# Query parts written once to the scratch, routed rows that carry their gate, and gathers that add into the x ring

## The chip, the cores and the metric

The kernel runs on one core of one Trainium2 chip. The metric is the device time of one execution in microseconds (us). The engines are PE (TensorE), PEld (its weight loads), DVE (VectorE), ACT (ScalarE), POOL (GpSimd) and SP (SyncE); SP computes nothing here and issues transfers. Sixteen DMA engines move the data.

## The reference

Four stages follow each other on x, 64 batches of 128 tokens with 128 features, in float32:

```python
x = x + _L0_xattn_ref(_layernorm(x, axis=-1), fside_BxSxS_0, ctx_1024, ctx_1024, L0_xattn_Wq, ...)
x = x + _L0_ffn_ref(_layernorm(x, axis=-1), L0_ffn_wqkv, L0_ffn_w1, L0_ffn_w2)
x = x + _L1_xattn_ref(_layernorm(x, axis=-1), ctx_1024, ctx_1024, L1_xattn_W_q, ...)
x = x + _L1_ffn_ref(_layernorm(x, axis=-1), L1_ffn_Wg, L1_ffn_bg, L1_ffn_W1, L1_ffn_W2)
```

Layer 0's attention has 16 heads of 8 features and 128 + 120 keys (a projected side input, and the context as it is); layer 1's has 120 keys from the context. `_L0_ffn_ref` is a mixture of 8 experts: each token goes to its best two, each expert computes `silu(x w1a) * (x w1g)` times w2, and the two results are weighted with `scores`, a softmax over the two logits, and added. `_L1_ffn_ref` is a small mixture of low-rank experts and stays as it is.

## The kernel before

**Stages.** `encoder` runs four: `attention_layer` for layer 0 (0 to about 562 us) with the router of the experts inside it (`Router`), `expert_tiles` (to about 948 us), `attention_layer` for layer 1 (to about 1340 us), and `adapter_layer`. The work of a stage goes by groups of four batches (GB = 4), 16 groups (NG). A step g of an attention layer does the scores, exponents and values of group g, the row maxima of group g + 1, and prepares group g + 2: its queries and keys are projected, split, sent through memory and loaded again. All engines' orders are written out by hand: a step has 8 units, a table `jobs` says which small job stands in which unit, and `INPUT_STAGES` and `ROUTE_STAGES` say between which of DVE's row maxima the layernorm and router pieces stand.

**The query path.** To keep float32 accuracy on bfloat16 matmuls, each query (and key) is written as a sum of three bfloat16 parts. ACT takes the projection out of PSUM (L511), POOL makes parts two and three (`split`, L395 to L401), and SP writes them to a scratch in HBM and loads them as stacks of rows, `stack_q` and `stack_k`. In a stack of keys the three parts a row group needs are the three different ones; in a stack of queries each part is needed three times. `write_q` (L329) therefore writes all three parts three times over, and `load_q` (L339) loads three times 24 rows of 8 KB each from a contiguous piece:

```python
for k in range(NPART):
    sp.dma_start(q_scr[p, pr, :, k].rearrange("a d h b s -> (d h) a (b s)"), ...)
...
    sp.dma_start(q_st[p][a:TERM_TOP:ROW_STEP, pr].rearrange("r h b s -> r (h b s)"),
                 q_scr[p, pr, a].rearrange("c d h b s -> (c d) (h b s)"))
```

pr is the half of the group (two batches each). In SP's step for group g stand, in layer 1: `write_q` of both halves, `write_k` of both, the wait for `k_written`, `load_k` and `load_q` of half 0, the store of the group before, `load_x`, `load_src`, and, once the scores of g are done (`free(1)`), `load_k` and `load_q` of half 1. In layer 0 `write_k` stands ahead of `write_q`. Half 0 is awaited by PE's row-maximum matmuls (`max_tile`, L836) at the start of the next step, half 1 in its middle.

**The experts.** In layer 0 `Router` normalises the layer's output again (POOL, `normalise`, L1020), works out two slots and two gates per token (DVE, `form_slots`, L1089), keeps the gates in `gates_all`, and POOL scatters the normalised rows of 512 bytes to their slots in `routed_in` (`scatter`, L1193, 8 indirect transfers per group). `expert_tiles` loads 136 tiles of 128 routed rows, runs each through its expert and stores it in `routed_out`; DVE takes the result out of PSUM with a copy (L1427). In layer 1 POOL gathers the two results of each token into `y_t` (`gather`, L408, 8 indirect transfers per group, three of them ahead of the split of the keys and five after the deviation), and DVE adds them, times their gates, to `base_t`, the stored x (`add_expert`, L633, 8 SCALAR_TENSOR_TENSOR per group at L643), before it takes the statistics (L649) and normalises (L666).

Of the kernel before, what the change touches and what calls it, by code (L numbers as in the profile page):

```python
# [15 lines left out]
E = 8  # L16
# [68 lines left out]
def attention_layer(nc, x_in, x_out, side_t_in, ctx_in, ctx_t_in, layer, consts, route, stacks, ys=None, expert_w=None):  # L85
# [82 lines left out]
    with ExitStack() as c:  # L168
# [31 lines left out]
        if not first:  # L200
            base_t = two(lambda p: sb(f"base{p}", [S, GB, D]))
            y_t = two(lambda p: sb(f"y{p}", [S, GB, TOP, D]))
            part_sum = sb("part_sum", [S, GB, D])

# [12 lines left out]
        if not first:  # L217
            gathered = [two(lambda p: sem(f"gathered{p}{k}")) for k in range(TOP)]
            first_added, summed = sem("first_added"), sem("summed")
# [44 lines left out]
        def _(sp):  # L264
            def load_x(gl):
                q = gl.par
                if first:
                    emptied(sp, gl + -NX, "OP")
                    sp.dma_start(x_t[gl.n % NX][:], x_in[gl.n]).then_inc(x_loaded[q], 16)
                else:  # L270
                    wait(sp, summed, gl.n - 1)
                    sp.dma_start(base_t[q][:], x_in[gl.n]).then_inc(x_loaded[q], 16)
# [31 lines left out]
            def step(g):  # L304
# [34 lines left out]
                def load_q(pr):  # L339
                    wait_apart(sp, q_written[pr], (g2.n + 1) * 16 * NPART, passed)  # L340
# [33 lines left out]
                if g4.exists:  # L374
                    load_x(g4)
# [13 lines left out]
        def _(pool):  # L389
# [18 lines left out]
            def gather(g4, first_one, last_one):  # L408
# [3 lines left out]
                if first_one == 0:  # L412
                    wait(pool, summed, g4.n - 1)
                for b, k in [(b, k) for k in range(TOP) for b in range(GB)][first_one:last_one]:
                    nc.gpsimd.indirect_dma_start(  # L415
                        out=y_t[g4.par][:, b, k], out_offset=None, in_=ys,
                        in_offset=bass.IndirectOffsetOnAxis(ap=route.slots_all[:, g4.n, b, k:k + 1], axis=0),
                    ).then_inc(gathered[k][g4.par], 16)

            def step(g):  # L420
# [45 lines left out]
                else:  # L466
# [4 lines left out]
                    gather(g + 4, 0, 3)  # L471
# [10 lines left out]
                    gather(g + 4, 3, GB * TOP)  # L482
# [6 lines left out]
            if first:  # L489
                fill_rest(0)  # L490
                pool.wait_ge(route.consts_loaded, 48)
# [5 lines left out]
        def _(act):  # L497
            def evac(g, k, job):
# [6 lines left out]
                if name == "QP":  # L505

                    wait(act, q_split, gj.n)
                    for pr in range(2):
                        wait(act, q_written[pr], gj.n * 16 * NPART)
# [72 lines left out]
        def _(dve):  # L582
# [50 lines left out]
            def add_expert(g3, part):  # L633

                q, (k, half) = g3.par, divmod(part, 2)
                if part == 0:
                    wait_apart(dve, x_loaded[q], (g3.pair + 1) * 16, passed)
                if half == 0:
                    wait_apart(dve, gathered[k][q], (g3.pair + 1) * GB * 16, passed)
                if part == 2:  # L640
                    dve.wait_ge(first_added, g3.n + 1)
                for b in range(2 * half, 2 * half + 2):
                    last = nc.vector.scalar_tensor_tensor(  # L643
                        (x_t[g3.n % NX] if k else part_sum)[:, b], y_t[q][:, b, k], route.gates_all[:, g3.n, b, k:k + 1],
                        (part_sum if k else base_t[q])[:, b], ALU.mult, ALU.add)
                if half == 1:
                    last.then_inc(summed if k else first_added, 1)

            def statistics(g3, part):  # L649
                if part == 0 and first:  # L650
# [1068 lines left out]
```

## Time and profile before

| | |
|---|---|
| median of 3 runs | 1575.35 us (1573.17 to 1576.34) |
| the profiled execution | 1575.79 us, its span 1574.1 us |
| PE busy | 1350.4 us, 86% of the span |
| DVE busy | 1147.3 us, 73% |
| ACT busy | 873.9 us, 56% |
| POOL busy | 856.8 us, 54% |
| the main queue of SP | 164752 packets, 209.27 MB, 43.4% of 16 engines |
| HBM | 148.13 MB read, 86.77 MB written |

The profile comes from one execution. Busy time says how long an engine's instructions ran; issuing, waiting and semaphores aren't in it. A DMA share is the mean busy share of the core's 16 DMA engines, 1.00 when all of them work; it counts the time that each packet took, so that it can read a little above 1. The 1.7 us between span and time lie around the execution.

### The profile page before, as it was taken

To read this page: it belongs to the slowest core of one execution; us is meant where nothing else is said; L and a number is where in the kernel's file an instruction comes from. 1 tells how busy PE (TensorE), PEld (TensorE's weight loads), DVE (VectorE), ACT (ScalarE), POOL (GpSimd) and SP (SyncE) were. 2 spreads that over 40 slices of the span, in tenths; PEclk is the share of its full clock that TensorE was granted. 3 is DMA by queue.
4 is the path that set the end of the run, shared out by engine and by line. 5 is a ranking of instruction groups with operands and counts; after the bars stand their busy time and mean duration, and the time that the engine had idled before them with its cause. 6 is when DMAs were issued, how large, how long until landed. Compare 5 with 4: busy or idle time off the path is not lost. (4 is left out here: it accounts for less than half of the span.)

```text
span 1574.1 us, 46689 instructions
## 1 busy us (share of the span) xinstructions
PE 1350.4 (86%) x16824; PEld 1114.2 (71%) x16824; DVE 1147.3 (73%) x3522; ACT 873.9 (56%) x1636; POOL 856.8 (54%) x1062
## 2 busy tenths in 40 slices
PE   1699999999999994799999962789888888769998
PEld 0377777777777873799999961567666667647677
DVE  5678988989888974465454444889988888457776
ACT  1267777776777762566666631356555555524444
POOL 4356887788877645344444446667666663022221
PEclk9699999999999996899999985799999899969999
DMA  6667777767776504122222225767677676022121
GB/s 180 200 180 214 219 223 227 220 192 237 220 214 219 189 30 171 59 63 65 62 65 63 64 64 150 215 207 224 205 221 224 198 231 182 34 68 74 67 77 52
DMA packets 183656, 238.89 MB, mean 152 GB/s; under 512 B 39312, under 2 KB 148880, under 8 KB 176272
## 3 DMA queue, kind: packets, MB, share of 16 engines
q1 hardware_dynamic: 164752, 209.27, 43.4%
q0 software_dynamic: 12544, 25.72, 5.3%
q8 instruction: 132, 2.16, 0.6%
q10 hardware_dynamic: 6144, 1.06, 0.4%
q14 instruction: 84, 0.69, 0.1%
HBM read 148.13 MB, written 86.77 MB: 149 GB/s over the span
## 5 line engine op out<-in xcount | busy, mean ns | idle before, releaser
L689 DVE TENSOR_REDUCE L_neg_max<-L_ps_mx 128x2 f32<-128x496 f32 (+1 forms) x768 | 493.9, 660 | 112.1 <-PE L_ps_mx L836 105.9
L551 ACT ACTIVATE L_p<-L_ps_sc 120x512 f32<-120x512 f32 (+1 forms) x768 | 420.0, 599 | 249.8 <-PE L_ps_sc L823 245.3
L836 PE MATMUL L_ps_mx<-stack_k,stack_q 118*128 118x248 bf16 (+1 forms) x2048 | 302.1, 252 | 78.9 <-DMA stack_q<-L_q_rows 38.4
L823 PE MATMUL L_ps_sc<-stack_q,stack_k 122*120 122x128 bf16 (+1 forms) x3072 | 302.6, 223 | 12.9 <-DMA stack_q<-L_mT 12.0
L823 PEld LDWEIGHTS L_ps_sc<-stack_q,stack_k 122*120 122x120 bf16 (+1 forms) x3072 | 242.0, 124 | 75.0 <-issue 35.0
L836 PEld LDWEIGHTS L_ps_mx<-stack_k,stack_q 118*128 118x128 bf16 x2048 | 149.2, 101 | 133.5 <-DMA stack_q<-L_q_rows 44.7
L856 PE MATMUL L_ps_o<-L_p,L_v 120*9 120x128 f32 (+1 forms) x6144 | 221.5, 277 | 2.5 <-ACT L_o_sb L578 2.0
L1419 DVE TENSOR_TENSOR M_hT<-M_act_a,M_ps_g 128x384 f32<-128x384 f32 x136 | 75.4, 554 | 134.8 <-ACT M_act_a L1379 129.1
L856 PEld LDWEIGHTS L_ps_o<-L_p,L_v 120*9 120x9 f32 (+1 forms) x6144 | 144.7, 91 | 39.2 <-issue 23.3
L1327 POOL COPY M_w<-stack_q 128x384 f32 x136 | 69.6, 512 | 151.5 <-PE M_ps_y L1360 146.1
L1197 POOL DMA_INDIRECT routed_in<-R_xn,R_slot x128 | 127.5, 996 | 42.1 <-issue 35.3
L415 POOL DMA_INDIRECT L_y<-routed_out,route_slots_all x128 | 125.3, 979 | 40.3 <-issue 33.3
L1374 ACT COPY M_w<-stack_k 128x768 f32 x136 | 113.1, 833 | 53.1 <-PE M_ps_g L1351 37.0
L1351 PE MATMUL M_ps_a<-M_xT,M_w 128*128 128x128 f32 x816 | 114.4, 277 | 0.0
L1351 PE MATMUL M_ps_g<-M_xT,M_w 128*128 128x128 f32 x816 | 114.1, 277 | 0.0
L1360 PE MATMUL M_ps_y<-M_w,M_hT 128*128 128x128 f32 x816 | 113.5, 276 | 0.0
L1379 ACT ACTIVATE M_act_a<-M_ps_a 128x384 f32<-128x384 f32 x136 | 66.7, 490 | 73.7 <-PE M_ps_a L1351 73.6
L1351 PEld LDWEIGHTS M_ps_a<-M_xT,M_w 128*128 128x128 f32 x816 | 102.7, 193 | 0.3 <-DVE M_xT L1413 0.3
L1351 PEld LDWEIGHTS M_ps_g<-M_xT,M_w 128*128 128x128 f32 x816 | 102.8, 193 | 0.0
L1360 PEld LDWEIGHTS M_ps_y<-M_w,M_hT 128*128 128x128 f32 x816 | 102.1, 192 | 0.2 <-DVE M_hT L1419 0.2
L395 POOL TENSOR_TENSOR L_rem<-L_kf,L_k_parts_sb 128x512 f32<-128x512 f32 (+1 forms) x30 | 34.0, 1134 | 114.6 <-ACT L_k_parts_sb L516 77.3
L578 ACT COPY L_o_sb<-L_ps_o 128x512 f32<-128x512 f32 x128 | 75.4, 589 | 15.7 <-issue 7.3
(194 smaller groups left out, 2412.1 us busy)
## 6 DMA issues: line engine op xcount, KB each, us to landing
L_q_rows<-L_q_parts_sb SPq DMA_DIRECT2D x192, 192.0 KB, 3.6
stack_q<-L_q_rows SPq DMA_DIRECT2D x192, 192.0 KB
stack_k<-L_k_rows SPq DMA_DIRECT2D x96, 372.0 KB
stack_k<-L_k_rows SPq DMA_DIRECT2D x96, 180.0 KB
L_k_rows<-L_k_parts_sb SPq DMA_DIRECT2D x32, 372.0 KB, 4.4
M_x<-routed_in SPq DMA_DIRECT2D x136, 64.0 KB
routed_out<-M_y POOLq DMA_DIRECT2D x136, 64.0 KB
x<-L_out SPq DMA_DIRECT2D x32, 256.0 KB, 5.4
```

Of the source, the lines that this page charges most:

```text
L415: nc.gpsimd.indirect_dma_start(out=y_t[g4.par][:, b, k], out_offset=None, in_=ys, in_offset=bass.IndirectOffsetOnAxis(ap=route.slots_all[: ...
L551: nc.scalar.activation(p_t[t][u % 2][:, quarter * 4 * S:(quarter + 1) * 4 * S], ps_sc[n % NSC][0:KEYS[t], :], ACT.Exp).then_inc(sc_read, 1)
L578: nc.scalar.copy(o_sb[:], ps_o[:]).then_inc(o_read, 1)
L689: nc.vector.tensor_reduce(neg_max[:, b, kk * HPB:(kk + 1) * HPB], v, AX.X, ALU.max, negate=True).then_inc(max_read, 1)
L823: last = mm(ps_sc[n % NSC][0:KEYS[t], j * S:(j + 1) * S], k_st[p][:, b // 2, h, b % 2, k0:k0 + KEYS[t]], q_st[p][:, b // 2, h, b % 2], sta ...
L836: last = mm(ps_mx[i % NMX][:, j * NK:(j + 1) * NK], q_st[p][0:TERM_TOP, b // 2, h, b % 2], k_st[p][0:TERM_TOP, b // 2, h, b % 2], start=Tr ...
L856: last = mm(ps_o[r:r + DH + 1, col:col + S], v_t[t][p][:, b, h, :], p_t[t][u % 2][:, j * S:(j + 1) * S], start=(t == 0), stop=(t == NT - 1))
L1197: self.nc.gpsimd.indirect_dma_start(out=self.route.xs, out_offset=bass.IndirectOffsetOnAxis(ap=self.slot[g.par][:, b, k:k + 1], axis=0), i ...
L1351: last = nc.tensor.matmul(out[:, k * S:(k + 1) * S], w1[th % NW][:, half + k * 128:half + (k + 1) * 128], xT[p][:], start=True, stop=True)
L1360: last = nc.tensor.matmul(ps_y[p][:, 0:D], hT[p][:, k * S:(k + 1) * S], w2[ty % NW][:, k * D:(k + 1) * D], start=(k == 0), stop=(k == FC - 1))
L1374: nc.scalar.copy(w1[tw % NW][:], w1_all[:, bass.ds(e_w * W1, W1)]).then_inc(w1_ready, 1)
L1419: nc.vector.tensor_tensor(hT[p][:], act_a[p][:], ps_g[p][:, 0:FC * S], ALU.mult).then_inc(hT_ready, 1)
```

## The change

1. The scratch for queries loses the dimension of the copies. `write_q` writes each part once: one transfer per half instead of three. `load_q` still loads three times 24 rows; its source now has an outer dimension of three with step 0 over 8 rows, so that the same 8 rows are read three times.
2. A routed row has 132 floats instead of 128 (ROW); float 129 is the token's gate for that expert. `Router.normalise` therefore makes two copies of each normalised group, one for each of its two experts, and `form_slots` writes the gates into them. The gate array goes.
3. `expert_tiles` loads 528-byte rows into a ring of six instead of four tiles, released by the result's evacuation instead of the transpose, and DVE's copy of the result out of PSUM becomes a multiplication by the row's gate.
4. In layer 1 `add_expert`, `base_t`, `y_t` and `part_sum` go. SP loads the stored x directly into a ring of seven x tiles, one group earlier, and POOL's gathers add into it (`compute_op=ALU.add`). The gathers of the first expert (four) wait for the load of x, those of the second (four) for the first ones. The statistics stand one unit earlier and wait for the second gathers.

```diff
-    q_scr = nc.dram_tensor(tag + "q_rows", (2, 2, NPART, NPART, DH, H, 2, S), BF16, kind="Internal").ap()
+    q_scr = nc.dram_tensor(tag + "q_rows", (2, 2, NPART, DH, H, 2, S), BF16, kind="Internal").ap()
...
-    NX = 6 if first else 5
+    NX = 6 if first else 7
...
+                emptied(sp, gl + -NX, "OP")
+                if not first:
+                    wait(sp, gathered[0][q], gl.pair * GB * 16)
+                sp.dma_start(x_t[gl.n % NX][:], x_in[gl.n]).then_inc(x_loaded[q], 16)
...
                 def write_q(pr):
-                    for k in range(NPART):
-                        sp.dma_start(q_scr[p, pr, :, k].rearrange("a d h b s -> (d h) a (b s)"),
-                                     q_parts[:, :, 2 * pr:2 * pr + 2].rearrange("r a b s -> r a (b s)")).then_inc(q_written[pr], 16)
+                    sp.dma_start(q_scr[p, pr].rearrange("a d h b s -> (d h) a (b s)"),
+                                 q_parts[:, :, 2 * pr:2 * pr + 2].rearrange("r a b s -> r a (b s)")).then_inc(q_written[pr], 16)
...
                     for a in range(NPART):
                         sp.dma_start(q_st[p][a:TERM_TOP:ROW_STEP, pr].rearrange("r h b s -> r (h b s)"),
-                                     q_scr[p, pr, a].rearrange("c d h b s -> (c d) (h b s)")).then_inc(st_loaded[p][pr], 16)
+                                     q_scr[p, pr, a].rearrange("d h b s -> d (h b s)").unsqueeze(0).to_broadcast([NPART, DH, 2 * H * S])).then_inc(st_loaded[p][pr], 16)
...
                 if first_one == 0:
-                    wait(pool, summed, g4.n - 1)
+                    pool.wait_ge(x_loaded[g4.par], (g4.pair + 1) * 16)
+                else:
+                    pool.wait_ge(gathered[0][g4.par], (g4.pair + 1) * GB * 16)
                 for b, k in [(b, k) for k in range(TOP) for b in range(GB)][first_one:last_one]:
                     nc.gpsimd.indirect_dma_start(
-                        out=y_t[g4.par][:, b, k], out_offset=None, in_=ys,
+                        out=x_t[g4.n % NX][:, b], out_offset=None, in_=ys,
                         in_offset=bass.IndirectOffsetOnAxis(ap=route.slots_all[:, g4.n, b, k:k + 1], axis=0),
-                    ).then_inc(gathered[k][g4.par], 16)
+                        compute_op=ALU.add).then_inc(gathered[k][g4.par], 16)
...
-                    gather(g + 4, 0, 3)
+                    gather(g + 4, 0, GB)
...
-                    gather(g + 4, 3, GB * TOP)
+                    gather(g + 4, GB, GB * TOP)
...
-                INPUT_STAGES = {
-                    (0, 1): (add_expert, 0), (1, 1): (add_expert, 1), (2, 0): (add_expert, 2),
-                    (2, 1): (add_expert, 3), (3, 0): (statistics, 0), (3, 1): (statistics, 1),
-                    (4, 0): (statistics, 2), (5, 1): (normalise, 0), (6, 0): (normalise, 1),}
+                INPUT_STAGES = {(2, 0): (statistics, 0), (2, 1): (statistics, 1), (3, 0): (statistics, 2),
+                                (5, 1): (normalise, 0), (6, 0): (normalise, 1)}
...
+ROW = D + 4
...
-        for b in range(GB):
-            last = vec.tensor_scalar(self.xn[g.par][:, b], self.out_t[g.par][:, b], self.mv[:, b, 0:1],
-                                     self.rstd[:, b:b + 1], ALU.subtract, ALU.mult)
+        for k in range(TOP):
+            for b in range(GB):
+                last = vec.tensor_scalar(self.xn[g.par][:, k, b, 0:D], self.out_t[g.par][:, b], self.mv[:, b, 0:1],
+                                         self.rstd[:, b:b + 1], ALU.subtract, ALU.mult)
...
+            v.tensor_copy(self.xn[g.par][:, 0, :, D], self.g0[:])
+            v.tensor_tensor(self.xn[g.par][:, 1, :, D], self.e2[:], self.g0[:], ALU.mult)
             v.tensor_copy(self.slot[g.par][:], self.slot_f[:]).then_inc(self.slot_ready, 1)
...
-                    wait(sp, x_turned, tl - NX + 1)
+                    wait(sp, y_ready, tl - NX + 1)
...
-                    nc.vector.tensor_copy(y_t[ty % NX][:], ps_y[p][:, 0:D]).then_inc(y_ready, 1)
+                    nc.vector.tensor_scalar(y_t[ty % NY][:], ps_y[p][:, 0:D], x_t[ty % NX][:, D:D + 1], None,
+                                            ALU.mult).then_inc(y_ready, 1)
```

SP's queue in a step of layer 1, before (the first number after the names is the destination's partitions, "x6" that six equal ones follow each other):

```order
L331 DMA L_q_rows<-L_q_parts_sb 128x3x256 x6
L326 DMA L_k_rows<-L_k_parts_sb 128x3x240 x2
L336 DMA stack_k<-L_k_rows 24x3840 x3
L342 DMA stack_q<-L_q_rows 24x4096 x3
L347 DMA x<-L_out 128x512
L272 DMA L_base<-x 128x512
L285 DMA L_srcT<-in_ctx_t 128x480
L336 DMA stack_k<-L_k_rows 24x3840 x3
L342 DMA stack_q<-L_q_rows 24x4096 x3
```

and with the change:

```order
L322 DMA L_q_rows<-L_q_parts_sb 128x3x256 x2
L318 DMA L_k_rows<-L_k_parts_sb 128x3x240 x2
L327 DMA stack_k<-L_k_rows 24x3840 x3
L333 DMA stack_q<-L_q_rows 24x1x4096 x3
L338 DMA x<-L_out 128x512
L264 DMA L_x<-x 128x512
L277 DMA L_srcT<-in_ctx_t 128x480
L327 DMA stack_k<-L_k_rows 24x3840 x3
L333 DMA stack_q<-L_q_rows 24x1x4096 x3
```

Four writes go; the loads keep their number, order and size, and have an access with one more dimension.

POOL in a step of layer 1, from the gathers ahead of the keys' split to the addition of the bias, before:

```order
L415 DMA L_y<-routed_out,route_slots_all 128x128 x3
L395 TENSOR_TENSOR L_rem<-L_kf,L_k_parts_sb 128x4x120
L399 CAST L_k_parts_sb<-L_rem 128x480
L401 TENSOR_TENSOR L_k_parts_sb<-L_rem,L_k_parts_sb 128x480
L479 TENSOR_SCALAR L_rstd<-L_mv 128x4
L481 TENSOR_TENSOR L_rstd<-L_rstd,C_half_neg 128x4
L415 DMA L_y<-routed_out,route_slots_all 128x128 x5
L487 TENSOR_TENSOR L_x<-L_x,C_bias_bc 128x512
```

and with the change:

```order
L411 DMA L_x<-routed_out,route_slots_all 128x128 x4
L389 TENSOR_TENSOR L_rem<-L_kf,L_k_parts_sb 128x4x120
L393 CAST L_k_parts_sb<-L_rem 128x480
L395 TENSOR_TENSOR L_k_parts_sb<-L_rem,L_k_parts_sb 128x480
L475 TENSOR_SCALAR L_rstd<-L_mv 128x4
L477 TENSOR_TENSOR L_rstd<-L_rstd,C_half_neg 128x4
L411 DMA L_x<-routed_out,route_slots_all 128x128 x4
L483 TENSOR_TENSOR L_x<-L_x,C_bias_bc 128x512
```

One gather moved ahead of the split, and all of them now write to x.

## Rows read from the trace of the kernel before

**Rows 1.** Windows by stage: us, busy us of each engine (instructions), clock, DMA share, GB/s.

```profile
core 0: us, PE busy (x) PEld busy (x) DVE busy (x) ACT busy (x) POOL busy (x), PEclk, DMA share, GB/s
0.00:562.00 562.00, 499.52 (x7654) 390.77 (x7655) 475.67 (x1407) 360.70 (x735) 389.61 (x429) 0.98 0.69 206
562.00:948.00 386.00, 331.92 (x3255) 323.94 (x3251) 196.88 (x627) 211.30 (x339) 183.96 (x322) 0.92 0.22 72
948.00:1340.00 392.00, 316.24 (x4352) 244.94 (x4353) 322.37 (x792) 200.40 (x379) 243.28 (x258) 0.89 0.68 207
```

**Rows 2.** Window of eight steps of layer 0 (third to tenth).

```profile
122.10:389.20 267.10, 259.01 (x4156) 208.73 (x4154) 239.50 (x759) 193.59 (x398) 206.78 (x225) 1.00 0.72 218
```

**Rows 3.** Window of ten steps of layer 1.

```profile
1028.10:1270.70 242.60, 210.10 (x3022) 166.09 (x3021) 213.40 (x521) 136.85 (x261) 160.64 (x170) 0.94 0.70 214
```

**Rows 4.** Groups of instructions: busy us, mean ns | idle before us <-releasers.

```profile
L415 POOL DMA_INDIRECT L_y<-routed_out,route_slots_all x128 | 125.3, 979 | 40.3 <-issue 33.3 <-POOLq L42 5.2 <-ACT L_k_parts_sb L516 0.3
...
L1025 POOL TENSOR_SCALAR R_xn<-L_out,R_mv,R_rstd 128x128 f32<-128x128 f32 x60 | 46.9, 791 | 1.6
...
L643 DVE SCALAR_TENSOR_TENSOR L_x<-L_y,route_gates_all,L_part_sum 128x128 f32<-128x128 f32 x64 | 38.5, 645 | 3.0 <-DMA L_y<-routed_out,route_slots_all 2.9
...
L643 DVE SCALAR_TENSOR_TENSOR L_part_sum<-L_y,route_gates_all,L_base 128x128 f32<-128x128 f32 x64 | 31.9, 541 | 0.0
```

**Rows 5.** Timeline around 1080 us: start, us, instructions [idle before <-releaser].

```profile
1079.10 2.55 DVE L643 SCALAR_TENSOR_TENSOR L_x<-L_y,route_gates_all,L_part_sum 128x128 f32<-128x128 f32 x2
...
1082.96 0.37 PE L836 MATMUL L_ps_mx<-stack_k,stack_q 118*128 118x120 bf16 x4 [2.41 <-DVE L_neg_max L689]
...
1084.69 2.03 PE L809 MATMUL L_misc<-C_w,L_attT 128*128 128x128 f32 x8
```

**Rows 6.** Windows of a few us each, by what the queues then hold.

```profile
326.20:328.20 2.00, 1.98 (x21) 1.50 (x19) 2.00 (x7) 2.00 (x6) 1.81 (x4) 1.00 1.06 294
341.00:344.00 3.00, 3.00 (x36) 2.02 (x37) 2.43 (x8) 2.09 (x5) 0.66 (x1) 1.00 0.79 232
345.20:347.20 2.00, 2.00 (x23) 1.75 (x22) 2.00 (x10) 1.71 (x5) 1.93 (x3) 1.00 0.77 279
1085.10:1086.90 1.80, 1.80 (x12) 1.80 (x12) 1.40 (x7) 0.00 (x0) 0.91 (x2) 0.50 0.00 0
1096.20:1099.50 3.30, 3.30 (x56) 2.20 (x53) 2.65 (x4) 3.04 (x7) 2.70 (x3) 1.00 0.74 258
```

**Rows 7.** The page's list of DMA issues: issues, KB each, us to landing.

```profile
L_q_rows<-L_q_parts_sb SPq DMA_DIRECT2D x192, 192.0 KB, 3.6
stack_q<-L_q_rows SPq DMA_DIRECT2D x192, 192.0 KB
stack_k<-L_k_rows SPq DMA_DIRECT2D x96, 372.0 KB
stack_k<-L_k_rows SPq DMA_DIRECT2D x96, 180.0 KB
```

**Rows 8.** Timeline of SP's queue, layer 1, one step.

```profile
1076.12 3.64 SPq L331 DMA_DIRECT2D L_q_rows<-L_q_parts_sb  x6
...
1085.50 2.22 SPq L336 DMA_DIRECT2D stack_k<-L_k_rows  x3
...
1093.03 2.20 SPq L336 DMA_DIRECT2D stack_k<-L_k_rows  x3
```

**Rows 9.** Timeline of POOL, layer 0, behind the last scatter of a step.

```profile
344.90 1.16 POOL L395 TENSOR_TENSOR L_rem<-L_kf,L_k_parts_sb 128x512 f32<-128x512 f32 x1 [3.24 <-issue]
```

**Rows 10.** Waits of PE in 0 to 122 us: us in total, times, longest.

```profile
PE L_ps_mx L836 <- DMA stack_q<-L_q_rows: 26.9, 3, 18.1
```

**Rows 11.** Waits of PE in 940 to 1028 us.

```profile
PE L_misc L783 <- DVE L_xn L671: 34.2, 2, 24.1
```

More of the change, by code:

```diff
@@ L373, in step @@
                     store(gm)
-                if g4.exists:
-                    load_x(g4)
+                g_next = g4 if first else g + 5
+                if g_next.exists:
+                    if not first and g_next.n == 1:
+                        load_x(g4)
+                    load_x(g_next)
                 if g3.exists:
@@ L489, in _ @@
             if first:
+                for p in range(2):
+                    nc.gpsimd.memset(rt.xn[p][:, :, :, D:ROW], 0.0)
                 fill_rest(0)
@@ L508, in evac @@
                     for pr in range(2):
-                        wait(act, q_written[pr], gj.n * 16 * NPART)
+                        wait(act, q_written[pr], gj.n * 16)
                     for dst in (qf[:], q_parts[:, 0]):
@@ L631, in evac, with statistics @@
                                             x_t[gj.n % NX][:].rearrange("s b d -> s (b d)"), ALU.add).then_inc(bank_emptied, 1)
-            def add_expert(g3, part):
-                q, (k, half) = g3.par, divmod(part, 2)
+            def statistics(g3, part):
                 if part == 0:
[L637 to L650, printed above, removed]
-                    dve.wait_ge(x_loaded[g3.par], (g3.pair + 1) * 16)
+                    if first:
+                        dve.wait_ge(x_loaded[g3.par], (g3.pair + 1) * 16)
+                    else:
+                        dve.wait_ge(gathered[1][g3.par], (g3.pair + 1) * GB * 16)
                     wait(dve, aggregated, g3.n)
-                elif part == 0:
-                    wait_apart(dve, summed, g3.n + 1, passed)
                 if part < 2:
@@ L1107, in form_slots @@
             self.after(dve, g, "slots")
+            v.tensor_copy(self.xn[g.par][:, 0, :, D], self.g0[:])
+            v.tensor_tensor(self.xn[g.par][:, 1, :, D], self.e2[:], self.g0[:], ALU.mult)
             v.tensor_copy(self.slot[g.par][:], self.slot_f[:]).then_inc(self.slot_ready, 1)
-            gates = self.route.gates_all[:, bass.ds(g.n, 1)] if not isinstance(g.pair, int) else self.route.gates_all[:, g.n:g.n + 1]
-            v.tensor_copy(gates[:, 0, :, 0], self.g0[:])
-            v.tensor_tensor(gates[:, 0, :, 1], self.e2[:], self.g0[:], ALU.mult)
             v.tensor_copy(self.route.slots_f[:, bass.ds(g.n * (GB * TOP), GB * TOP)], self.slot_f[:].rearrange("s b k -> s (b k)"))
@@ L1165, in fill @@
             for b in range(GB):
-                last = self.nc.tensor.transpose(misc[:, b * S:(b + 1) * S], self.xn[g.par][:, b], self.route.ident[:])
+                last = self.nc.tensor.transpose(misc[:, b * S:(b + 1) * S], self.xn[g.par][:, 0, b, 0:D], self.route.ident[:])
         elif name == "RQ":
@@ L1272, in expert_tiles @@
         w1_all, w2_all = stacks.w1(), stacks.w2()
-        NX, NW, PIECES = 4, 3, 16
+        NX, NY, NW, PIECES = 6, 4, 3, 16
         w1 = [sb(f"w1_{i}", [D, W1]) for i in range(NW)]
         w2 = [sb(f"w2_{i}", [128, W2]) for i in range(NW)]
-        x_t = [sb(f"x{i}", [S, D]) for i in range(NX)]
+        x_t = [sb(f"x{i}", [S, ROW]) for i in range(NX)]
         xT = two(lambda p: sb(f"xT{p}", [D, S]))
@@ L1279, in expert_tiles @@
         hT = two(lambda p: sb(f"hT{p}", [128, FC * S]))
-        y_t = [sb(f"y{i}", [S, D]) for i in range(NX)]
+        y_t = [sb(f"y{i}", [S, D]) for i in range(NY)]
         ps_x, ps_y = two(lambda p: pb(f"ps_x{p}", [D, 512])), two(lambda p: pb(f"ps_y{p}", [S, 512]))
@@ L1289, in expert_tiles @@
             ("x_turned", "xT_ready", "a_done", "g_done", "silu_ready", "hT_ready", "y_done", "y_ready", "w1_ready", "w2_ready"))
-        y_stored = [sem(f"y_stored{i}") for i in range(NX)]
+        y_stored = [sem(f"y_stored{i}") for i in range(NY)]
         block = c.enter_context(nc.Block())
@@ L1329, in step @@
                     pool.wait_ge(y_ready, ts + 1)
-                    pool.dma_start(ys[ts * S:(ts + 1) * S], y_t[ts % NX][:]).then_inc(y_stored[ts % NX], 16)
+                    pool.dma_start(ys[ts * S:(ts + 1) * S], y_t[ts % NY][:]).then_inc(y_stored[ts % NY], 16)
             run(step)
-            for i in range(NX):
-                pool.wait_ge(y_stored[i], TILES // NX * 16)
+            for i in range(NY):
+                pool.wait_ge(y_stored[i], TILES // NY * 16)
         @block.tensor
```

27 lines of the change are left out of this document (8 added, 19 removed).

## The prediction

> **What bounds the kernel now.** First the windows by stage [rows 1]: in layer 0 PE is busy 499.5 of 562 us, in the experts' stage 331.9 of 386, in layer 1 316.2 of 392. The change touches the first three. Then one level lower. A step of layer 0 takes 267.1 / 8 = 33.4 us, of which PE works 32.4, 97%: PE is the bound, DVE (29.9) and POOL (25.9) follow [rows 2]. A step of layer 1 takes 242.6 / 10 = 24.3 us; PE works 21.0 and DVE 21.3, neither all the time [rows 3]. The timeline shows why: a pair of DVE's additions of the experts' results lasts 2.55 us at 1079.10, PE then waits 2.41 us for the row maximum behind it, and the matmul group that follows takes 2.03 us for eight [rows 5]. So DVE holds PE up, and this is what the removal of the additions could give back.
>
> The last thing read is how the transfers are spread, since every step sends stacks through memory. Look at the DMA share in windows in which one kind of transfer fills the queues [rows 6]: with writes from 128 partitions it is 1.06, all sixteen engines; with loads of 24 rows it is 0.77 (345.2) and 0.74 (1096.2), about 12 of 16, although several such loads are queued at once. So a transfer is cut over a number of engines that divides its outer count (12 is the largest divisor of 24 up to 16), and successive loads go to the same twelve; otherwise queued loads would fill the other four.
>
> **The change, part by part.**
>
> *Loads of the queries, the term that decides.* The source of each of the 192 loads [rows 7] had an outer count of 24; it now has 3 (three times the same 8 rows), the destination still 24. By the rows, engines are a common divisor of the outer counts: 3 instead of 12, and always the same three. No row shows an outer count of 3, so this is an inference. The speed of one busy engine is bytes over share: 258 / (16 x 0.74) = 21.8 KB per us and 279 / (16 x 0.77) = 22.6 [rows 6]; I take 22. A load of 192 KB (196.6 thousand bytes) puts 16.4 on each of twelve engines, 0.75 us, and 65.5 on each of three, 3.0 us. Six per step: 4.5 us before, 17.9 after.
>
> The Trainium skill, page "DMA: Bandwidth & Descriptors", section "Rules for kernel authors", says that a leading zero-stride broadcast of c copies confines the whole transfer to at most c engines, which is this access; the measured 12 of 16 for 24 rows agrees with the page's way of choosing the number, and without the rule the sum below would be that of the first rival.
>
> *What else these three engines carry.* Layer 0: mean busy time per engine is 0.72 x 33.4 = 24.0 us per step [rows 2]. Of it the 24-row loads are (4.5 + 8.7) x 12/16 = 9.9, where 8.7 is the keys: six of 372 KB on twelve engines at 22. The rest, 14.1, is spread over all sixteen. Query writes are 4.3 of that: six of 192 KB over 16 engines at 294 / (16 x 1.06) = 17.3 KB per us [rows 6, 7]. Two thirds of the writes go, -2.8. After: 17.9 + 8.7 + 11.3 = 37.9 us per step on each of the three. As a packed window reads 1.06, busy time overstates occupancy by some 6%: 35.8. I take 36.5 for the step, +3.1.
>
> Layer 1: 0.70 x 24.3 = 17.0 [rows 3]; 24-row loads (4.5 + 4.2) x 12/16 = 6.5; the rest 10.5, less 2.8 is 7.7. After: 17.9 + 4.2 + 7.7 = 29.8, over 1.06 is 28.1. Here the queue also runs dry once a step, between the keys' write and the loads that wait for its landing: share 0.00 for 1.8 us [rows 6], which stays. 28.1 + 1.8 = 29.9 us, +5.6. Who waits: the loads of half 1 go out at 1093.0 [rows 8] and would hold the three engines for some 11 us, so the next step's writes, due a step after 1076.1, stand behind them, then the loads of half 0, then PE's row maxima and with them everything in PE's order.
>
> *Additions on DVE.* 128 instructions, 38.5 + 31.9 = 70.4 us, 4.4 per step [rows 4], go, with the stalls of rows 5. Under a step set by three DMA engines at 29.9 us this gives nothing; the cover is 29.9 - 21.0 of PE. It decides only in the first rival.
>
> *Gathers that add.* As many as before, 0.98 us and 0.3 of issuing each [rows 4]. One moves ahead of the keys' split, which makes the keys 1.3 us later; the first four wait for x, loaded a step earlier; the second four for the first. In the steady state both have long landed. What an adding gather costs is in no row: between the 0.98 of a plain one and twice that; POOL has 24.3 - 16.1 us free of which twice would take 8. I take no more. In the first step of layer 1 the chain of x, first and second gathers is exposed: +3 us.
>
> *Second normalised copy.* Four more instructions of 0.79 us on POOL per step of layer 0, +3.2 [rows 4]. POOL idles 3.24 us behind the last scatter [rows 9], waiting for the keys: covered, barely. If the cover were gone, PE's keys come late. In the last step nothing covers it: +2 us. The gates' two small DVE writes only change their target.
>
> *Experts' stage.* DVE multiplies instead of copying. PE is the bound and DVE works 196.9 of 386 us [rows 1]: nothing, even at 0.3 us more for each of 136 tiles. The longer hold on an x tile is met by two more tiles, and 528-byte instead of 512-byte rows add 3% to the small transfers: nothing.
>
> *Start of the layers.* The first stacks are awaited in the open: up to 18.1 us in layer 0 [rows 10]; in layer 1 PE also waits for the first normalised x, 34.2 us [rows 11]. Three query loads take 8.9 instead of 2.2 us, +6.7; four writes fewer, issued in 3.64 us for six [rows 8], give most of 2.8 back; half 1 is partly exposed. +6 per layer, 12.
>
> **The sum**, over 14 inner steps of each layer: 14 x 3.1 = 43, 14 x 5.6 = 78, starts 12, first gathers 3, last copies 2: +138. On the profiled execution's 1575.8 us (span 1574.1 and 1.7 around it), which is within 0.5 us of the median of 1575.35, that is 1714 us.
>
> Its bounds: at 18.4 KB per us (232 / (16 x 0.79), the slowest row of loads [rows 6]) the queries take 21.4 us, the keys 10.4 and 5.0, the steps 38 to 41 and 34: some +230, 1805 us. At a fifth faster than 22, since three engines have less company than twelve, they take 15: steps of 34 and 27, +60 with the starts, 1635 us.
>
> **Rivals.**
>
> 1. *The copies don't confine the loads* (the engines follow the destination's 24 rows). Then layer 1 gets the additions' time back: at most 24.3 - 21.0 = 3.3 us per step, less the 1.3 us by which the keys are later, so 2.0; 14 x 2.0 = 28 us, and fewer query writes pay for the first gathers: 1548 us (1525 to 1565). Layer 0 stays at PE's 97%. For it speaks that the destination is unchanged; against it that no row shows a transfer on more engines than its outer count allows. It decides from a query load of under about 1.6 us per engine: then three engines carry less than 22 us in a step.
>
> 2. *Adding gathers are dear.* If one costs POOL 2.5 us instead of 1.3, POOL's step in layer 1 grows from 160.6 / 10 + 8 x 0.3 = 18.5 us [rows 3] by 10 to 28, and the split of the keys is late. For it: the engine must read x too; against it: POOL only makes descriptors. Without confinement about 1575.8 + 14 x 6 = 1660 us; with it, hidden in part, 1740 to 1800.
>
> 3. *The two effects nearly cancel*: three engines at over 26 KB per us in layer 1, and DVE's relief used at the start of each step: 1573 to 1600.
>
> **Chances and range.** Forecast 0.77; rival 1 0.13; rival 2 0.06; rival 3 0.04. From 1610 to 1800 lie nearly all of the forecast and rival 2, 8 in 10 together; rival 1 is left out. A measurement of this kernel can tell about 0.2%, 3 us. Faster by more: rival 1 and a little of 3, 0.14; within: 0.03; slower: 0.83.
>
> **What would show it.** In the changed profile: windows with query loads alone read a DMA share near 0.19 instead of 0.75; PE's waits for `stack_q` from the scratch, a few us in all inner steps now, grow to several us per step in layer 1; steps of 36 to 37 and about 30 us; DVE's idle time grows while its busy time falls by 70 us; HBM writes fall by 192 x 2/3 x 0.197 = 25 MB. Wrong would be a share of 0.75 there, or long waits of POOL behind its gathers.

## The result, and the profile after

The changed kernel takes 1755.75 us (median of 8 runs, 1751.51 to 1759.74) against 1575.85 (8 runs, 1569.67 to 1581.83) of the kernel before beside it: a ratio of 1.1144 [1.112, 1.1168], 11% slower. The span of its profiled execution is 1758.1 us, 184.0 more than before's 1574.1; the prediction had 138.

The windows by stage of the changed kernel, cut where its stages change hands, and then eight steps of layer 0 and ten of layer 1 (columns as in [rows 1]):

```profile
0.00:628.00 628.00, 516.42 (x7621) 401.62 (x7621) 476.16 (x1404) 362.64 (x735) 428.10 (x483) 0.94 0.54 165
628.00:1023.00 395.00, 332.99 (x3285) 324.34 (x3283) 205.09 (x630) 211.78 (x340) 197.48 (x329) 0.92 0.24 71
1023.00:1520.00 497.00, 329.40 (x4324) 248.85 (x4325) 259.33 (x667) 201.57 (x377) 317.20 (x260) 0.81 0.51 137
1520.00:1758.10 238.10, 206.42 (x1599) 157.38 (x1597) 153.48 (x700) 102.77 (x185) 40.05 (x54) 0.92 0.18 61
...
176.60:476.90 300.30, 270.81 (x4169) 215.66 (x4165) 240.25 (x769) 195.16 (x400) 238.32 (x265) 0.95 0.57 175
1121.50:1428.80 307.30, 218.03 (x3020) 167.37 (x3020) 170.75 (x440) 138.49 (x260) 207.68 (x170) 0.86 0.54 144
```

Before, PE worked 97% of a step of layer 0. Now such a step (read from the fifth on) takes 300.3 / 8 = 37.5 us with PE at 90%, a step of layer 1 30.7 us with PE at 71%. The mean DMA share fell to 0.57 and 0.54 (before 0.72 and 0.70 [rows 2, 3]). Averages alone would clear the DMA engines. The share of a stretch in which query loads are nearly all that is under way does not. The timeline of SP's queue of the changed kernel around two halves of a step of layer 0:

```profile
422.45 2.25 SPq L327 DMA_DIRECT2D stack_k<-L_k_rows  x3
424.74 2.18 SPq L333 DMA_DIRECT2D stack_q<-L_q_rows  x3
...
436.80 0.91 SPq L318 DMA_DIRECT2D L_k_rows<-L_k_parts_sb  x2
```

and the window in between:

```profile
431.00:436.00 5.00, 5.00 (x69) 3.82 (x67) 4.33 (x21) 4.08 (x8) 4.69 (x5) 1.00 0.22 85
```

A share of 0.22 for 5 us is 3.5 of sixteen engines' time, where [rows 6] read 0.77 for the same loads. Small packets of other queues are in it. SP's queue by itself reads, in the same window:

```profile
q1 hardware_dynamic: 54, 0.39, 18.9%
```

That is 0.189 x 16 = 3.0 engines, as forecast. Per busy engine the whole window gives 85 / (16 x 0.22) = 24.1 KB per us, SP's queue alone 390 / 5 / 3.02 = 25.8. The three engines agree with the rule of the Trainium skill that the prediction drew on (page "DMA: Bandwidth & Descriptors", section "Rules for kernel authors"): a leading zero-stride broadcast of c copies leaves at most c engines.

The waits of the changed kernel in ten steps of layer 1 (engine, line <- what it waited for: us in total, times, longest):

```profile
PE L_ps_mx L817 <- DMA stack_q<-L_q_rows: 68.2, 12, 9.6
POOL L_x L411 <- DMA L_x<-x: 51.5, 10, 6.9
...
POOL L_rem L389 <- ACT L_q_parts_sb L509: 18.1, 10, 2.1
```

and in eight steps of layer 0:

```profile
POOL L_rem L389 <- ACT L_k_parts_sb L514: 35.2, 8, 4.8
...
PE L_misc L1148 <- POOL R_xn L1008: 25.7, 8, 3.3
```

In layer 1 PE waits for the query stacks, as predicted. In layer 0 it hardly does: in every step it waits 3.2 us for something the prediction had called covered, the second normalised copy. The timeline of the changed kernel shows that wait and what it is part of, POOL's step from the copies to the keys of the next group:

```profile
407.91 6.24 POOL L1008 TENSOR_SCALAR R_xn<-L_out,R_mv,R_rstd 128x128 f32<-128x128 f32 x8
414.30 1.09 PE L1148 MATMUL L_misc<-C_ident,R_xn 128*128 128x128 f32 x4 [3.25 <-POOL R_xn L1008]
...
465.90 1.16 POOL L389 TENSOR_TENSOR L_rem<-L_kf,L_k_parts_sb 128x512 f32<-128x512 f32 x1 [4.30 <-ACT L_k_parts_sb L514]
```

PE's transposes for the router (L1148) need only the first copy but start with the end of the second. The projection of the keys stands behind them in PE's order, ACT takes it out, and POOL, its copies long done, waits 4.3 us for ACT: a loop POOL, PE, ACT, POOL.

The three groups of instructions that the change touched most (columns as in [rows 4]):

```profile
L411 POOL DMA_INDIRECT L_x<-routed_out,route_slots_all x128 | 200.1, 1563 | 117.4 <-DMA L_x<-x 71.6 <-issue 29.3 <-DMA L_x<-routed_out,route_slots_all 15.9
...
L1008 POOL TENSOR_SCALAR R_xn<-L_out,R_mv,R_rstd 128x128 f32<-128x128 f32 x120 | 93.5, 795 | 1.6
...
L1409 DVE TENSOR_SCALAR M_y<-M_ps_y,M_x 128x128 f32<-128x128 f32 x136 | 45.8, 337 | 7.8 <-PE M_ps_y L1342 0.6
```

An adding gather holds POOL 1.56 us, a plain one 0.98 [rows 4]. The queues show why it costs the DMA engines too. Of the changed kernel's page:

```profile
q1 hardware_dynamic: 111824, 184.40, 33.5%
q0 software_dynamic: 26880, 25.98, 7.0%
...
HBM read 148.41 MB, written 61.90 MB: 120 GB/s over the span
```

and of the kernel before:

```profile
q0 software_dynamic: 12544, 25.72, 5.3%
```

q0 has 14336 packets more, 112 for each of the 128 gathers, and its share rises from 83 to 123 us of every engine (5.3% of 1574.1, 7.0% of 1758.1), 2.5 us per step of layer 1. The adding is the cause: the run after_plain_gathers, told below, moves the same 25.98 MB with the 12544 packets of before, in 4.9% of its span. By the Trainium skill (page "Perfetto Trace Analysis", section "DMA Instruction — SWDGE (GPSIMD)") the bar of such a transfer on POOL ends with its last descriptor, not with its data; a longer bar beside more packets agrees with that. HBM writes fell by 24.9 MB, as predicted.

**Where the 184 us are.** The result matmuls of the experts (M_ps_y) run from 644.7 to 930.2 us before and from 714.5 to 1000.0 after, 285.5 us both times. So 69.8 us arise ahead of them, in layer 0 and its tail; none in the experts' tiles; 114.2 behind them. Of those, 12.2 lie between the last result and the first normalised x (930.2 to 953.2 before, 1000.0 to 1035.2 after) and 101.5 between that and the last output of layer 1 (at 1374.1 before, 1557.6 after). The adapter takes 0.5 more (199.9 and 200.4).

### The profile page after: what moved, and what is told of

The parts are those of the page before. It is cut to its first block and busy times, and to the rows that moved or that the text cites. A ratio compares the mean times of both kernels' runs of the same rounds, so it can differ in the third digit from the quotient of the medians.

```text
span 1758.1 us, 46491 instructions
## 1 busy us (share of the span) xinstructions
PE 1385.2 (79%) x16824; PEld 1132.2 (64%) x16824; DVE 1094.1 (62%) x3398; ACT 878.8 (50%) x1636; POOL 982.8 (56%) x1124
## 3 DMA queue, kind: packets, MB, share of 16 engines
q0 software_dynamic: 26880, 25.98, 7.0%
q10 hardware_dynamic: 6144, 1.06, 0.4%
## 5 line engine op out<-in xcount | busy, mean ns | idle before, releaser
L817 PE MATMUL L_ps_mx<-stack_k,stack_q 118*128 118x248 bf16 (+1 forms) x2048 | 308.8, 257 | 163.3 <-DMA stack_q<-L_q_rows 149.9
L804 PE MATMUL L_ps_sc<-stack_q,stack_k 122*120 122x128 bf16 (+1 forms) x3072 | 308.3, 226 | 32.8 <-DMA stack_q<-L_mT 32.2
L804 PEld LDWEIGHTS L_ps_sc<-stack_q,stack_k 122*120 122x120 bf16 (+1 forms) x3072 | 248.2, 127 | 104.2 <-DMA stack_q<-L_mT 44.3
L817 PEld LDWEIGHTS L_ps_mx<-stack_k,stack_q 118*128 118x128 bf16 x2048 | 153.4, 103 | 216.2 <-DMA stack_q<-L_q_rows 159.2
L411 POOL DMA_INDIRECT L_x<-routed_out,route_slots_all x128 | 200.1, 1563 | 117.4 <-DMA L_x<-x 71.6
L837 PE MATMUL L_ps_o<-L_p,L_v 120*9 120x128 f32 (+1 forms) x6144 | 235.2, 289 | 2.7 <-ACT L_o_sb L576 2.0
L837 PEld LDWEIGHTS L_ps_o<-L_p,L_v 120*9 120x9 f32 (+1 forms) x6144 | 148.5, 94 | 48.0 <-issue 26.0
L389 POOL TENSOR_TENSOR L_rem<-L_kf,L_k_parts_sb 128x512 f32<-128x512 f32 (+1 forms) x30 | 41.6, 1388 | 155.7 <-ACT L_k_parts_sb L514 155.7
L1008 POOL TENSOR_SCALAR R_xn<-L_out,R_mv,R_rstd 128x128 f32<-128x128 f32 x120 | 93.5, 795 | 1.6
```

The source lines that it names most:

```text
L411: nc.gpsimd.indirect_dma_start(out=x_t[g4.n % NX][:, b], out_offset=None, in_=ys, in_offset=bass.IndirectOffsetOnAxis(ap=route.slots_all[: ...
L804: last = mm(ps_sc[n % NSC][0:KEYS[t], j * S:(j + 1) * S], k_st[p][:, b // 2, h, b % 2, k0:k0 + KEYS[t]], q_st[p][:, b // 2, h, b % 2], sta ...
L817: last = mm(ps_mx[i % NMX][:, j * NK:(j + 1) * NK], q_st[p][0:TERM_TOP, b // 2, h, b % 2], k_st[p][0:TERM_TOP, b // 2, h, b % 2], start=Tr ...
L837: last = mm(ps_o[r:r + DH + 1, col:col + S], v_t[t][p][:, b, h, :], p_t[t][u % 2][:, j * S:(j + 1) * S], start=(t == 0), stop=(t == NT - 1))
L1008: last = vec.tensor_scalar(self.xn[g.par][:, k, b, 0:D], self.out_t[g.par][:, b], self.mv[:, b, 0:1], self.rstd[:, b:b + 1], ALU.subtract, ...
```

## The experiments

Each ratio compares a kernel with the kernel before, measured beside it. Steps are read from SP's query writes: eight of layer 0 from the fourth write on, ten of layer 1, also from the fourth. Before they take 33.4 and 24.3 us.

### The two halves of the change: q_once and rest_only

q_once is the kernel before with part 1 of the change alone (`q_scr`, `write_q`, `load_q`, and the waits that count the writes); rest_only is the changed kernel with those undone.

> The kernel before with the query part of the change alone: parts written once, loads from a source of three times the same 8 rows; copies, gates, gathers and additions stay. Theory A (the outer count of 3 confines each load to three DMA engines): windows with query loads alone read a share of 0.19 to 0.22; steps of layer 1 of 28 to 30 us (24.3 before), since no adding gathers stand behind the loads of x; steps of layer 0 of 34 to 36 us (33.4 before); in all 1650 to 1700 us. Rival B (the second copy on POOL and the adding gathers make the loss, the loads are hidden): within 15 us of 1575, L1 steps under 25 us.

> The change without its query part: queries written three times and loaded from 24 contiguous rows as before; rows with gates, second copy and adding gathers as changed. Theory A' (the two parts have separate places: the second copy on POOL sets layer 0's loss, through PE's wait for the first transposes of the router, 25.7 us in eight steps of the changed kernel): layer 0 steps of 36 to 37.5 us, wait of PE for POOL's R_xn still about 3 us per step, though no load is confined. Layer 1: DVE's 4.4 us per step go, gathers cost 1.56 instead of 0.98 us each, so 23 to 25.5 us per step. In all 1615 to 1650 us. Rival (all of the loss is the confined loads): under 1560 us with layer 0 at 33.4 us.

Measured: q_once 1733.0 us, 1.1039 [1.0987, 1.1092], steps of 37.7 and 30.2 us. rest_only 1650.8 us, 1.0492 [1.0447, 1.0537], steps of 37.6 and 25.2 us. PE's waits in eight steps of layer 0, of q_once:

```profile
PE L_ps_mx L835 <- DMA stack_q<-L_q_rows: 30.7, 8, 5.9
```

and of rest_only:

```profile
PE L_misc L1149 <- POOL R_xn L1009: 25.8, 8, 3.3
```

So writing once with confined loads costs 10.4% and the rest alone 4.9%, together 15.3%, but both at once 11.4%: layer 0's step goes to 37.6 us by either, with a different wait each time, and stays there with both.

### Is it the outer count, or the rereading? padded_copies

The kernel before, still writing three copies, with one unused row behind every eight, so that source rows can't merge into one dimension of 24:

```diff
-    q_scr = nc.dram_tensor(tag + "q_rows", (2, 2, NPART, NPART, DH, H, 2, S)
+    q_scr = nc.dram_tensor(tag + "q_rows", (2, 2, NPART, NPART, DH + 1, H, 2, S)
...
-                                     q_scr[p, pr, a].rearrange("c d h b s -> (c d) (h b s)"))
+                                     q_scr[p, pr, a, :, 0:DH].rearrange("c d h b s -> c d (h b s)"))
```

> The kernel before, all three copies of the queries still written, but each copy padded by one row in the scratch, so that a load's source reads as 3 x 8 rows instead of 24; no row is read twice and no byte more is moved. Theory A (outer count decides the engines): share 0.19 to 0.22 in windows of query loads alone, about as slow as the query part alone plus its larger writes, 1660 to 1720 us. Rival C (reading the same rows of HBM three times, or step 0, is what is slow): 1575 us, share 0.75.

Measured: 1829.1 us, 1.1632 [1.1584, 1.1681]; steps of 42.1 and 32.2 us. In 421 to 430 us, with little but query loads under way, SP's queue reads three engines again (0.191 x 16 = 3.1):

```profile
q1 hardware_dynamic: 92, 0.71, 19.1%
```

Nothing is read twice and no step is 0, yet it is slower by 96 us than q_once, which writes each part once. The outer count of 3 is the cause. The size was missed (1660 to 1720 was expected): the steps are 4.4 and 2.0 us longer than q_once's. The two thirds of the writes that stay run partly on the same three engines and are the likely reason; no run takes them away by themselves.

### Lifting the confinement: after_by_row and q_once_by_row

Rows of a stack may stand in any order that queries and keys share. Both are loaded in the order (row, copy), with outer count 8, in the changed kernel and in q_once:

```diff
-                                     k_scr[p, pr].rearrange("c d h b s -> (c d) (h b s)"))
+                                     k_scr[p, pr].rearrange("c d h b s -> d c (h b s)"))
...
-                                     q_scr[p, pr, a].rearrange("d h b s -> d (h b s)").unsqueeze(0).to_broadcast([NPART, DH, 2 * H * S]))
+                                     q_scr[p, pr, a].rearrange("d h b s -> d (h b s)").unsqueeze(1).to_broadcast([DH, NPART, 2 * H * S]))
```

> The changed kernel with the rows of both stacks in the order (row, copy) instead of (copy, row): the sources read 8 x 3 rows, each still written once, outer count 8 for queries and keys. Theory A: 8 of 16 engines, share about 0.5 in windows of such loads; the waits for stack_q in layer 1 go, layer 1 steps of 23 to 25.5 us, layer 0 stays at about 37 us by the second copy: 1610 to 1650 us, as rest_only or up to 15 us below it. Rival (step 0 itself confines or slows): stays near 1755 us.

> The kernel before, queries written once, both stacks in the order (row, copy), so that loads have an outer count of 8; nothing of the gates or the gathers changed. Theory A: no confinement to three engines, two thirds of the query writes saved; layer 0 is bound by PE at 33.4 us per step and layer 1 by DVE and PE at 24.3, so the saving is hidden: 1560 to 1580 us. Rival D (eight engines are still too few: queries and keys put 26 to 30 us per step on each): layer 0 steps of 34 to 35 us, 1590 to 1610 us.

Measured: after_by_row 1665.8 us, 1.0601 [1.0556, 1.0646]; steps of 37.6 and 25.9 us. q_once_by_row 1583.9 us, 1.0062 [1.0038, 1.0086]; steps of 34.0 and 25.5 us. In a window of such loads (416 to 418 us of after_by_row) SP's queue has a share of 0.504, eight engines. With eight the query part costs 0.6% (9.5 us by the medians) instead of 10.4%: the confinement is nearly all of it, and writing once gives nothing back on the whole. The time lies between what the two theories named, 1560 to 1580 and 1590 to 1610. The changed kernel gains 90 us, some 16 of them in layer 0's first steps and most of the rest in layer 1; layer 0's later steps stay at 37.6, with PE's wait for POOL alone. Its time is above the 1610 to 1650 expected. That called for the next runs.

### Layer 0's other wait: by_row_early_normed and by_row_one_copy

by_row_early_normed gives `normed`, the signal that PE's transposes wait for, after the first copy; the scatters and the next statistics wait for a new one, `copied`:

```diff
-        for k in range(TOP):
+        for k, done in ((0, self.normed), (1, self.copied)):
             for b in range(GB):
...
-        last.then_inc(self.normed, 1)
+            last.then_inc(done, 1)
...
+        pool.wait_ge(self.copied, g.n + 1)
```

by_row_one_copy drops the second copy: both experts' rows are scattered from the first, so that the second expert's rows carry the first gate. Both are edits of after_by_row.

> after_by_row, in which the router's normalisation signals PE after its first copy (four instructions) and only the scatter waits for the second. POOL's work is unchanged. Theory E (PE's wait for the signal, 26.2 us in eight steps, makes layer 0's loss): layer 0 steps 33.4 to 34.5 us, 45 to 60 us below after_by_row's 1666, so 1605 to 1620. Rival F (POOL's total work of some 32 us per step makes it): layer 0 steps of 36 us or more, 1640 to 1666 us.

> after_by_row without the second normalised copy: the second expert's rows are scattered from the first copy and carry the first gate, so the result is another one; POOL has 3.2 us less per step of layer 0. Theory E and F both: layer 0 steps of 33.4 us, about 1605 us. If it lies more than 10 us below by_row_early_normed, POOL's work counts beside the wait.

Measured: 1618.2 us, 1.0276 [1.0235, 1.0317], with steps of 34.2 us in layer 0, 47.6 us below after_by_row's median; and 1611.8 us (one run) without the copy. So it isn't POOL's 3.2 us of work that costs, but PE's wait behind it: an earlier signal gives 47.6 us. That removing the work gives more is not shown: the one run lies within the four of by_row_early_normed, 1611.4 to 1618.4.

### Both waits of layer 0 at once: after_early_normed

The same early signal in the changed kernel itself, still on three engines.

> The changed kernel as it is (query loads with outer count 3), with the signal that PE's router transposes wait for given after the first normalised copy instead of the second. It asks which of two waits sets layer 0's step of 37.5 us. Theory A (two bounds of the same size lie side by side in layer 0: the loads on three engines alone gave 37.5 to 38 us per step in the run with part 1 only, the second copy alone 37.5 in the run without part 1; PE's wait is put down to POOL because it happens to come last): the wait for R_xn of 25.7 us in eight steps shrinks, waits for the row loads grow in its place, layer 0's step stays at 36.5 to 38 us, time 1735 to 1757. Theory E (the second copy alone sets it): layer 0's step falls to 34.2 as it did with the by-row order, time 1755.8 - 48 = about 1708.

Measured: 1751.5 us, 1.1126 [1.1068, 1.1185]; steps of 38.0 and 30.4 us. PE's waits in layer 0 now:

```profile
PE L_ps_mx L817 <- DMA stack_q<-L_q_rows: 29.9, 8, 6.3
...
PE L_misc L1149 <- POOL R_xn L1009: 0.2, 1, 0.2
```

The wait of 25.7 us for POOL is gone, 29.9 us for the stacks stand in its place, and the time is within 5 us of the changed kernel's. Two bounds of the same length lay side by side.

### What the adding gathers cost: by_row_plain_gathers, after_plain_gathers, by_row_early_plain

Each drops `compute_op=ALU.add` from its parent (after_by_row, the changed kernel, by_row_early_normed), so that a gather overwrites the x tile: the stored x and the first expert's result are left out of layer 1.

> after_by_row with gathers that overwrite the x tile instead of adding to it, so layer 1 works on the second expert's result alone; count, order and waits of the gathers stay. Theory G (the adding form itself is dear, 1.56 instead of 0.98 us on POOL each, and delays the keys' split): gathers back to about 0.98 us, layer 1 steps of 22 to 23.5 us instead of 25.8, 1620 to 1635 us. Rival H (it is the new waits for x and for the first gathers, or the position of the fourth gather): gathers cheaper but steps above 25 us, over 1650 us.

> The changed kernel with gathers that overwrite the x tile instead of adding into it, so layer 1 computes without its residual x (that addition is left out). It asks whether the adding gathers count beside the confined loads. Theory A (layer 1's step of 30.7 us is set by the three engines' work): it stays at 29.5 to 30.7 us, time 1735 to 1756. Theory G (adding gathers on POOL set it): 14 x 2.4 = 34 us less, as with the by-row order, about 1722.

> The changed kernel with the by-row order of the stacks (outer count 8), the early signal and gathers that overwrite the x tile (the residual of layer 1 is left out). Everything named so far is then taken away: confinement, PE's wait for the second copy, the cost of adding. If these three are the whole account, the time is that of the kernel before with queries written once in by-row order, 1584, or 1618.2 - 33.6 = 1585, or less by what DVE's 128 removed additions give back: 1560 to 1590. If it stays above 1600, a fourth cost is open (the second copy's work on POOL, or the wait of the gathers for x). Below 1575.9 would say that the removal of DVE's additions is worth something once nothing else holds the step.

Measured, one run each: 1632.2 us, 33.6 below after_by_row, with steps of layer 1 of 24.6 us where 22 to 23.5 was expected; 1729.7, 26.0 below the changed kernel, with steps of 29.4 instead of 30.7 us; 1582.2, 36.0 below by_row_early_normed. The group of gathers in by_row_plain_gathers:

```profile
L411 POOL DMA_INDIRECT L_x<-routed_out,route_slots_all x128 | 124.7, 974 | 58.4 <-issue 31.7 <-DMA L_x<-x 22.8 <-DMA L_x<-routed_out,route_slots_all 2.1
```

after_plain_gathers speaks for neither theory as written: of the 34 us that adding costs without confinement 26 show with it, 18 of them in 14 steps. The DMA engines' work fell too, since the 2.5 us of extra packets went, so POOL's share and theirs are not told apart. by_row_early_plain closes the account: with all three costs removed the time is that of q_once_by_row within 2 us. So the removal of DVE's additions gives nothing on the whole. Two successive steps of its layer 1, in windows, show what takes part of it back:

```profile
1120.60:1141.90 21.30, 19.06 (x298) 15.17 (x297) 17.49 (x44) 13.39 (x26) 13.87 (x16) 1.00 0.59 185
1141.90:1169.00 27.10, 22.16 (x316) 17.34 (x317) 17.20 (x47) 14.06 (x27) 18.28 (x20) 0.87 0.57 182
```

and what stands in the second, POOL's timeline, then the waits of PE:

```profile
1154.49 0.97 POOL L411 DMA_INDIRECT L_x<-routed_out,route_slots_all  x1 [2.22 <-DMA L_x<-x]
```

```profile
PE L_ps_mx L817 <- DMA stack_q<-L_q_rows: 4.9, 1, 4.9
```

One step runs at the 21 us that rival 1 took as its floor, the next gives it back: the gathers stand ahead of the keys' split and wait for x, and PE then waits for the stacks. The mean is 24.3, that of before. Beside q_once_by_row, which loads with the same outer count of 8 and still adds on DVE (25.5 us a step), something is gained: 14.3 us from the first normalised x to the last output of layer 1, of which the slow profiled execution of q_once_by_row (1589.3 us, its median 1583.9) may explain some 5. But 8.2 us are lost elsewhere: 5.0 ahead of the first normalised x, 3.2 ahead of the experts' results.

### Is the wait for x worth something by itself? by_row_x_first

by_row_early_normed with layer 1's `load_x(g + 5)` moved from behind the loads of half 0 to the head of SP's step.

> The kernel of the run by_row_early_normed (by-row stacks, early signal, 1618.2 us) with layer 1's load of x at the head of SP's step instead of behind the loads of half 0, so some 15 us earlier. It asks whether the gathers' wait for x costs time of its own: in that run POOL waited 15.0 us for it in ten steps of layer 1. Theory W (the wait delays the split of the keys and with it PE): POOL's wait for L_x<-x goes, steps of layer 1 fall from 25.6 by up to 1.5 us, 14 x 1.5 = 21 us, about 1597 us; a sum of POOL's step from rows (eight gathers of 1.56 + 0.3, 14.9; two splits 5.7; rstd 1.3; bias 1.27: 23.2 us) says that it can't come below that before's 24.3 by much, so that it doesn't beat before. Theory P (POOL's own work with adding gathers sets the step): the wait turns into another, 1610 to 1620 us.

Measured: 1614.9 us, 1.0266 [1.0212, 1.032], against 1618.2. The gathers' idle time for x fell from 27.1 us to 8.3:

```profile
L412 POOL DMA_INDIRECT L_x<-routed_out,route_slots_all x128 | 200.2, 1564 | 50.0 <-issue 31.9 <-DMA L_x<-x 8.3 <-DMA L_x<-routed_out,route_slots_all 7.5
```

but PE's wait for the stacks in some ten steps stayed (29.3 us in the parent):

```profile
PE L_ps_mx L818 <- DMA stack_q<-L_q_rows: 29.6, 6, 7.1
```

The wait for x was no cost of its own here: the runs overlap (1608.6 to 1617.7, the parent 1611.4 to 1618.4). The same move was not tried with the loads on three engines. No kernel of this study beats the one before.

## Why the prediction was right, and where its terms failed

**Direction and mechanism: right.** 1714 us was forecast, with the loads on three engines as the cause. The share of 0.19 of SP's queue, the 24.9 MB and the steps of layer 1 came nearly as said (DVE's busy time fell by 53 us instead of 70), and padded_copies and after_by_row show the cause by itself. Rival 1 is refuted by the share; rival 3 by both steps. Rival 2 was half right: an adding gather costs 1.86 us with its issuing, not 2.5, and the adding cost 26 to 36 us.

**Speed of one engine.** "I take 22": by the prediction's own reading, a whole window, 24.1 was measured, 2.7 us per load instead of 3.0 and 16.3 per step instead of 17.9. SP's queue alone gives 25.8, or 15.2 per step. Over ten steps of layer 1 a packet of 8 KB took 346 ns on average, with 48 of them per step on each of the three: 16.6.

**Layer 1's step**, predicted 29.9 and rounded to 5.6 more than before, measured 30.7, 6.5 more: 13 us of the 46 missing. The step that failed is "I take no more" for the adding gathers: without the adding the step is 29.4 (after_plain_gathers). With the two measured terms the same sum gives (16.3 + 4.2 + 7.7 + 2.5) / 1.06 + 1.8 = 30.8. "In the steady state both have long landed" failed as well: POOL waits 5 us per step for x, and the load of x stands in the same queue behind confined loads. What that wait costs under confinement was not measured; without confinement it cost nothing that could be measured (by_row_x_first).

**Layer 0's step**, predicted 36.5, measured 37.5: 15 us missing. For the DMA alone the term was too small (q_once: 37.7), and a faster engine makes that worse: with 16.3 us of query loads the same sum gives (16.3 + 8.7 + 11.3) / 1.06 = 34.2. So the three engines' work alone doesn't account for this step; PE waits for their loads in every step of q_once, but what fills the other 3.5 us stays open. The wrong mechanism is another one: "POOL idles 3.24 us behind the last scatter, waiting for the keys: covered, barely". That idle time was no slack, for it is the return leg of the loop: POOL waits there for keys which PE projects only after the transposes that wait for POOL's copies. The text asked whether POOL has 3.2 us to spare in a step; what mattered is who waits for the copies and how long beforehand they are done. Rows of the kernel before told it. PE's waits in the window of [rows 2] have:

```profile
PE L_misc L1166 <- POOL R_xn L1025: 0.4, 1, 0.4
```

That wait is small, but its timeline shows what stands behind it:

```profile
361.65 3.13 POOL L1025 TENSOR_SCALAR R_xn<-L_out,R_mv,R_rstd 128x128 f32<-128x128 f32 x4
...
364.93 0.63 PE L1166 MATMUL L_misc<-C_ident,R_xn 128*128 128x128 f32 x4
```

PE's transposes started 0.15 us behind the copies' end, and so they did in each of the first twelve such steps (0.14 to 0.15). The copies were ready just in time, and 3.2 us more landed in full. In the changed kernel this error costs little, since confinement alone makes the step as long; without confinement it costs the 47.6 us of by_row_early_normed.

**First gathers**, predicted 3 us, measured 12.2: the first gather waits 8.6 us for x, and twelve gathers stand ahead of the first normalised x at 1.86 us each. by_row_early_plain, where they are plain, needs 28.0 us from the last result to the first normalised x instead of 35.0 in by_row_early_normed: 7 of the 12.2 are the adding.

**Starts and tails**, predicted 14, measured 22: layer 0 with its tail gives 69.8 us, of which 14 x 4.15 = 58 are its inner steps, and layer 1's 101.5 hold 14 x 6.5 = 91. What the 8 us more consist of was not followed up.

**Experts' stage**, predicted 0: right, 285.5 us twice. A multiplication takes 337 ns instead of 285.

**DVE's additions**, predicted to give nothing under confinement: the time fits, but no run adds them back to test it. Without confinement rival 1 took 28 us for them; by_row_early_plain gained some 9 to 14 in layer 1 beside q_once_by_row, and lost most of that elsewhere.

**The sum** was 46 us short: 15 and 13 in the steps, 9 in the first gathers, 8 in starts and tails.

## What to carry to other kernels

Before a transfer is rewritten to save bytes, count the outermost dimension of its access on both sides: here 8 rows three times in one order ran on three engines and cost 10%, the same rows in the other order under 1%. Idle time of an engine covers added work only if nobody waits for that work's end: look in the trace before at how long behind the work's end the consumer starts, and where it starts at once, expect the whole addition, and signal the consumer at the part that it needs. When two parts of a change each lengthen a step to the same length, undoing one alone shows nothing.

## What the runs showed of the hardware that was not expected

- An indirect gather that adds into SBUF holds POOL 1563 ns instead of 974 to 979, has 112 packets more, and takes each DMA engine 2.5 us per eight gathers more for the same 64 KB each.
- Three engines with little company moved 24.1 KB per us each, twelve 21.8 to 22.6 [rows 6]. By SP's queue alone it is 25.8 against 21.9 and 23.2 (in the windows at 1096.2 and 345.2). Confined transfers run only a tenth to a fifth faster per engine.
